# Two head groups accumulate their value products in one PSUM bank and share one drain

## The diff under test

Groups 0 and 1 accumulate in PV together, and so do groups 2 and 3. The weights of an odd group are read 16 columns further left, so that they begin with 16 of the zero columns of the neighbour in front, and its values and ones land in rows 16 to 24 of the band, while the even group adds zeros there. PV is drained twice in a step instead of four times. The items oT0 and oT2 are gone from the tables, oT1 and oT3 stay where they were; the reciprocal after each takes 32 elements a partition in place of 16, and two multiplications follow instead of one.

```diff
--- before.py
+++ after.py
@@ -62,14 +62,14 @@
 
 
 MISC = {1: ("m1", "attend"), 2: ("oT3", "finish"), 3: ("xoT", "finish"), 4: ("xT", "project"), 5: ("m2", "attend"),
-        6: ("out", "finish"), 7: ("oT0", "attend"), 8: ("q", "project"), 9: ("m3", "attend"), 10: ("k", "project"),
-        11: ("oT1", "attend"), 12: ("v", "prepare"), 13: ("m0", "prepare"), 14: ("oT2", "attend")}
+        6: ("out", "finish"), 8: ("q", "project"), 9: ("m3", "attend"), 10: ("k", "project"),
+        11: ("oT1", "attend"), 12: ("v", "prepare"), 13: ("m0", "prepare")}
 SHIFTS = {NB - 2: {8: "xs0", 11: "xs1", 15: "xs2"}, NB - 1: {2: "xs3", 7: "xs4", 11: "xs5", 13: "xs6"}}
 LEAD = 8
 CAUSAL_MISC = {0: ("oT3", "finish"), 1: ("m1", "attend"), 3: ("xoT", "finish"), 4: ("out", "finish"),
-               5: ("m2", "attend"), 6: ("oT0", "attend"), 7: ("v", "prepare"), 8: ("xT", "project"),
+               5: ("m2", "attend"), 7: ("v", "prepare"), 8: ("xT", "project"),
                9: ("m3", "attend"), 10: ("oT1", "attend"), 11: ("q", "project"), 12: ("k", "project"),
-               13: ("m0", "prepare"), 14: ("oT2", "attend")}
+               13: ("m0", "prepare")}
 OPENING = {10: ("xT", "project"), 11: ("q", "project"), 12: ("m0", "prepare"), 13: ("k", "project"),
            14: ("v", "prepare")}
 FIRST_STEP, LAST_STEP = -2, NB
@@ -184,7 +184,7 @@
         MS = sb("MS", [128, 2, NT, 2, MAX_PARTS, HG // 2], BF16)
         MT = sb("MT", [MAX_PARTS * HG, 2, T], BF16)
         OT = sb("OT", [128, T])
-        RL = sb("RL", [128, NT, HG])
+        RL = sb("RL", [128, NT, 2 * HG])
         XO = sb("XO", [128, NT, D])
         XOT = sb("XOT", [128, T])
         Y = sb("Y", [128, NT, D])
@@ -400,6 +400,13 @@
             GROUP_TURNS = 6 if causal else 8
             HALF = T // 2
 
+            PAIRS_OF_GROUPS = NG // 2
+
+            def values_of(b, t, g, j):
+
+                at = (g * HG + j) // share * 32 - g % 2 * 16
+                return VO[:, b % 2, t, :, :].rearrange("p h c -> p (h c)")[:, at:at + 32]
+
             def narrow(t):
 
                 return causal and t >= NT // 2
@@ -483,7 +490,7 @@
                     elif item[0:2] == "oT":
                         g = int(item[2])
                         ob = b - 1 if g == NG - 1 else b
-                        pe.wait_ge(S["ot_ready"], ob * NG + g + 1)
+                        pe.wait_ge(S["ot_ready"], ob * PAIRS_OF_GROUPS + g // 2 + 1)
                         for i in range(NT):
                             m = pe.transpose(PM[:, i * 128:(i + 1) * 128], OT[:, i * 128:(i + 1) * 128], ident)
                     elif item[0:2] == "zT":
@@ -523,12 +530,12 @@
 
                     g, t = divmod(u, NT)
                     pe.wait_ge(S["p_ready"], 2 * turn(b, u + 1))
-                    if t == 0 and (b, g) != (0, 0):
-                        pe.wait_ge(S["ot_ready"], b * NG + g)
+                    if t == 0 and g % 2 == 0 and (b, g) != (0, 0):
+                        pe.wait_ge(S["ot_ready"], b * PAIRS_OF_GROUPS + g // 2)
                     for j in range(HG):
-                        kv = (g * HG + j) // share
-                        m = pe.matmul(PV[32 * j:32 * j + 32, q0(t):T], VO[:, b % 2, t, kv, :],
-                                      P[:, u % 4, j, q0(t):T], start=(t == 0), stop=(t == NT - 1))
+                        m = pe.matmul(PV[32 * j:32 * j + 32, q0(t):T], values_of(b, t, g, j),
+                                      P[:, u % 4, j, q0(t):T], start=(t == 0 and g % 2 == 0),
+                                      stop=(t == NT - 1 and g % 2 == 1))
                     m.then_inc(S["pv_done"], 1)
 
                 def score_t(b, u, half, j):
@@ -712,10 +719,8 @@
                                     dst, src = P[:, u % 4, 2 * half + j, :], ONE_B[j][:, :]
                                 nc.scalar.activation(dst, src, ACT.Exp).then_inc(S["p_ready"], 1)
 
-                        if half == 0 and "attend" in st and t == 0 and g > 0:
-                            first = b == 0 and g == 1
-                            drain_group(b, g - 1, None if first else
-                                        misc_count(b, place(b, "oT3" if g == 1 else f"oT{g - 2}")))
+                        if half == 0 and "attend" in st and u == UNITS // 2:
+                            drain_group(b, 1, misc_count(b, place(b, "oT3")) if b else None)
                         if half == 0 and "finish" in st and u == 0:
                             drain_group(b - 1, NG - 1, misc_count(b, -1))
                         if half == 0 and u - 0.5 in plan(b):
@@ -808,15 +813,18 @@
 
                 def divide(b, ob, g, part):
 
-                    o = PM[:, :].rearrange("p (i h c) -> p i h c", i=NT, h=HG)
+                    o = PM[:, :].rearrange("p (i m c) -> p i m c", i=NT, c=16)
                     if part == 0:
                         nc.vector.reciprocal(RL[:, :, :], o[:, :, :, HD]).then_inc(S["rl_ready"], 1)
                     else:
-                        v.wait_ge(S["rl_ready"], ob * NG + g + 1)
-                        nc.vector.tensor_tensor(
-                            XO[:, :, g * HG * HD:(g + 1) * HG * HD].rearrange("p i (h d) -> p i h d", d=HD),
-                            o[:, :, :, 0:HD], RL[:, :, :].unsqueeze(3).to_broadcast([128, NT, HG, HD]),
-                            ALU.mult).then_inc(S["misc_free"], 1)
+                        v.wait_ge(S["rl_ready"], ob * PAIRS_OF_GROUPS + g // 2 + 1)
+                        for k in range(2):
+                            at = (g - 1 + k) * HG * HD
+                            ins = nc.vector.tensor_tensor(
+                                XO[:, :, at:at + HG * HD].rearrange("p i (h d) -> p i h d", d=HD),
+                                o[:, :, k::2, 0:HD], RL[:, :, k::2].unsqueeze(3).to_broadcast([128, NT, HG, HD]),
+                                ALU.mult)
+                        ins.then_inc(S["misc_free"], 1)
 
                 def read_item(b, u, part):
```

More of the change, by code:

```diff
@@ L1649, in value @@
             else:
-                pe.wait_ge(*((S2["ot_ready"], NB * NG) if b == 2 else (S2["p_ready"], 2 * NB * NG * 6)))
+                pe.wait_ge(*((S2["ot_ready"], NB * NG // 2) if b == 2 else (S2["p_ready"], 2 * NB * NG * 6)))
             for i in range(NT):
```

## What the kernel has to compute

```python
# first attention                                  # second: 4 key/value heads, causal
dot = jnp.einsum('bthd,bshd->bhts', q, kk)
att = jax.nn.softmax(dot, axis=-1)
out = jnp.einsum('bhts,bshd->bthd', att, v).reshape(b, t, k)
return jnp.einsum('btk,ok->bto', out, Wu) + bu
```

## Where the time went without the edit

| | before |
|---|---|
| median of 3 runs | 1091.53 us (1087.08 to 1092.92) |
| the profiled execution's own time | 1084.92 us |
| its span in the profile | 1083.1 us |
| TensorE busy (matmul) | 911.8 us, 84% |
| VectorE busy | 856.8 us, 79% |
| ScalarE busy | 704.3 us, 65% |
| GpSimd busy | 603.6 us, 56% |
| mean granted TensorE clock | 0.935 |

### Its profile

One profiled execution on the slowest core, in us unless ns is written; L12 is line 12 of the kernel. 1 busy time (PEld: TensorE's weight loads), 2 busy tenths in 40 slices (PEclk: granted clock), 3 DMA queues, 4 the chain that ended last, 5 costly groups with the idle time before them and its releaser, 6 DMA issues.

```text
span 1083.1 us, 20661 instructions
## 1 busy us (share of the span) xinstructions
PE 911.8 (84%) x7233; PEld 448.0 (41%) x7233; DVE 856.8 (79%) x1804; ACT 704.3 (65%) x1362; POOL 603.6 (56%) x747
## 2 busy tenths in 40 slices
PE   1699999999999999824999987799998898988771
PEld 0222333332323323213887764345454454444361
DVE  5788898988888798343778988779888989788566
ACT  1278887878787787703777762366666667766644
POOL 1424263858576553553115475768778666575345
PEclk9999999999999999966999997689999999999996
DMA  7464462727272712403788774224124123120002
GB/s 208 102 184 138 147 168 107 199 101 227 94 219 92 215 69 109 144 22 99 231 250 258 226 229 115 79 38 102 53 51 102 46 58 83 39 47 2 1 11 68
DMA packets 86927, 128.14 MB, mean 118 GB/s; under 512 B 12324, under 2 KB 59684, under 8 KB 85796
## 3 DMA queue, kind: packets, MB, share of 16 engines
q1 hardware_dynamic: 82728, 118.42, 37.7%
q0 software_dynamic: 4096, 8.40, 2.7%
HBM read 64.13 MB, written 62.13 MB: 117 GB/s over the span
## 4 chain that ended last, share of the span: by engine, by line
PE 31%; DVE 14%; POOL 5%; issue 2%; ACT 1%; DMA 0%; POOLq 0%; DVEq 0%; ACTq 0%; SPq 0%
DVE MX L780 5%; PE PS L584 5%; PE PV L530 4%; PE PS L1268 4%; PE PS L1270 3%; PE PS L1269 3%; PE PM L471 2%; PE PS L546 2%; DVE YM L291 2%; DVE stat L251 2%; PE PV L1279 1%; DVE HL L1391 1%; PE PV L1309 1%; PE PS L560 1%; POOL XNS L291 1%
## 5 line engine op out<-in xcount | busy, mean ns | idle before, releaser
L780 DVE TENSOR_REDUCE MX<-PS 128x2 f32<-128x1024 f32 (+2 forms) x448 | 504.5, 1139 | 100.0 <-PE PS L584 47.4
L713 ACT ACTIVATE arena<-PS 128x512 f32<-128x512 f32 (+1 forms) x896 | 459.5, 567 | 146.1 <-PE PS L550 60.3
L584 PE MATMUL PS<-ops 48*128 48x512 bf16 (+3 forms) x1024 | 290.3, 361 | 45.3 <-DVE MX L780 29.7
L530 PE MATMUL PV<-arena,VO 128*32 128x512 f32 (+3 forms) x2048 | 239.6, 541 | 1.2 <-ACT arena L713 1.2
L550 PE MATMUL PS<-ops 50*128 50x512 bf16 x512 | 168.8, 388 | 11.4 <-ACT arena L713 10.9
L584 PEld LDWEIGHTS PS<-ops 48*128 48x128 bf16 x1024 | 72.0, 96 | 241.1 <-issue 159.0
L546 PE MATMUL PS<-ops 50*128 50x512 bf16 (+1 forms) x384 | 124.9, 366 | 4.8 <-ACT arena L713 2.4
L272 POOL TENSOR_TENSOR ve<-mv,eps 128x4 f32<-128x4 f32 x47 | 12.7, 270 | 140.2 <-DVE mv L260 139.9
L1391 DVE TENSOR_TENSOR HL<-H,HH 128x512 fp32r<-128x512 f32 x92 | 70.4, 765 | 21.8 <-ACT HH L1335 20.2
L1368 POOL TENSOR_TENSOR ZL<-ZF,ZH 128x512 fp32r<-128x512 f32 x23 | 30.1, 1310 | 87.1 <-ACT ZH L1349 83.3
L1144 POOL DMA_INDIRECT grouped_rows<-ZB,SLOT x64 | 63.2, 987 | 19.5 <-issue 18.0
(11 more groups left out here) (192 smaller groups left out, 1735.2 us busy)
## 6 DMA issues: line engine op xcount, KB each, us to landing
WB<-expert_weights SPq DMA_DIRECT2D x46, 512.0 KB, 5.0
grouped_rows<-RT SPq DMA_DIRECT2D x80, 256.0 KB, 2.8
ops<-scratch_q SPq DMA_DIRECT2D x64, 192.0 KB, 4.9
expert_weights<-WST SPq DMA_DIRECT2D x8, 1024.0 KB, 7.1
scratch_q<-SPL SPq DMA_DIRECT2D x16, 384.0 KB, 2.6
ops<-scratch_k SPq DMA_DIRECT2D x32, 192.0 KB
ZTK<-grouped_rows SPq DMA_DIRECT2D x23, 256.0 KB, 4.4
grouped_rows<-YOUT SPq DMA_DIRECT2D x23, 256.0 KB, 4.4
```

The costliest lines, as they stand in the source:

```text
L530: m = pe.matmul(PV[32 * j:32 * j + 32, q0(t):T], VO[:, b % 2, t, kv, :], P[:, u % 4, j, q0(t):T], start=(t == 0), stop=(t == NT - 1))
L584: m = pe.matmul(bank[:, at:at + keys(i)], QO[r, b % 2, h // 2, i * 128:(i + 1) * 128], KO[r, b % 2, keys_at(h), 0:keys(i)], start=at == 0, ...
L713: nc.scalar.activation(dst, src, ACT.Exp).then_inc(S["p_ready"], 1)
L780: nc.vector.tensor_reduce(mx, src, AX.X, ALU.max).then_inc(S["a_free"], 1)
```

## Forecast, written ahead of the run

TensorE and VectorE were taken to alternate in holding the pace. Gains of 6.4 us in the first attention (8 steps of 0.8) and 8 us in the second (1.0 a step) sum to 14.4 us: 1077 us, range 1068 to 1086.

## On the chip

The edit saved 1.1% of the run time.

The changed kernel takes 1076.97 us (median of 4 runs, 1073.09 to 1080.99) against 1089.30 us for the kernel before on the same occasions (4 runs, 1086.04 to 1092.92). The ratio is 0.9889, with a 95% interval of 0.9858 to 0.9920: faster by 1.1%.

The account below looks back on a forecast made before the run.

Parts of the forecast that it names:

- TensorE and VectorE hold the pace by turns, and ScalarE's drains are off the path: Steady part of both attentions: TensorE fullest, VectorE close behind, two score buffers between; halved drains save 19 us off the path.
- 32 sets of transposes at 0.59 us are 18.9 us off the fullest engine, and most of that reaches the end: TensorE's queue before the next scores: sets go from 64 to 32, saving 18.9 us; not all reaches the end.
- Two hand-overs of the PM bank a step go away: Each step loses two PM hand-overs, like the one behind which the q projection waited 1.22 us for VectorE; no separate term.
- 0.8 us a step in the first attention, 1.0 us in the second: Gain taken per step: 6.4 us over the first attention's 8 steps, 8 us in the second, where VectorE has more room.
- 14.4 us in all: Whole kernel: 6.4 us from the first attention plus 8 us from the second, giving the 1077 us forecast.
- The other side: Wider reciprocal and paired multiplications hold PM, delaying maxima in 32 places by 0.5 us; about 1100 us; slower by over 0.5%: 0.03.
- The reciprocals as a whole: VectorE's reciprocals: 64 of 247 ns become 32, each twice as wide, saving some 6 us.

## Looking back

### Why the prediction came out, and which step of it failed

The time was forecast as 1077 us and measured as 1076.97 us, but mostly not for the reasons given, and that the two agree so closely is luck. The sum priced transposes that were worth nothing in the first attention and left out the wait that was worth most there. The eleven steps that the profiled pair times one against the other gained 12.2 us, where the sum took 9.8 for as many, and the stages beside them gave 5.8 back. It also took its 14.4 us from 1091.5 us, the median of three runs, where four runs of the kernel before give 1089.3 and the gain was 12.3.

- **TensorE and VectorE hold the pace by turns, and ScalarE's drains are off the path.** The first half holds: in the changed kernel the two were as full as before, 50.3 and 48.4 of 54 us in one stretch. The second is right in kind and a little off in size. With a ScalarE copy of about the same length put back where each left-out drain stood, a step of the first attention took 0.2 us more.
- **32 sets of transposes at 0.59 us are 18.9 us off the fullest engine, and most of that reaches the end.** This is the step that failed, wholly in the first attention and in part in the second. With those 32 sets alone put back on TensorE the kernel took 1076.1 us, against 1077.0 us without them, and six steps of the first attention, at full clock, 303.1 against 303.0 us. The next scores need a buffer that VectorE's maximum must free. Behind the transposes TensorE waited 0.34 us for it; without them it waits 0.93 us. An engine that is busy 93% of a stretch is not the limit at each place in it. In the second attention the sets do cost: in a step at full clock, 37.8 us with the sets alone back, 37.1 without, and 38.2 in the kernel before. But with the hand-overs kept and next to no transposes the same step took 38.1 us, so leaving out the transposes alone would have gained hardly anything there either.
- **Two hand-overs of the PM bank a step go away, "like the one for which the q projection stood 1.22 us".** The prediction named the main cause here and gave it no term of its own. An item here is the set of transposes of one head group with VectorE's division of it; the change leaves out two a step, those of the first and the third group. **In the first attention the gain is that wait:** the projection right behind the first item stood in TensorE's queue until VectorE had divided, and no scores went out meanwhile. In the trace nearly all of the 1.22 us is a maximum of 1.20 us that VectorE's program has between the reciprocal (228.16) and the multiplication (229.59) that frees the bank; no run moved it. With the hand-overs and divisions of both items back, and next to no transposes, six steps at full clock took 307.8 us; with the first item alone back 307.6 us; with the second item alone 303.2 us. The changed kernel has 303.0 us, and the kernel before 308.7 us. So it is one hand-over a step that counts, not two: behind the second item the next user of the bank comes three units later, and nothing waits. In the second attention, too, the second item alone was worth little (37.25 against 37.10 us in the step at full clock) and the first nearly all (38.04), but there its transposes and its hand-over are each enough for most of that. The Trainium skill states on its page "PSUM — Partial Sum Buffer", section "Engine vs sequencer instructions", that matmuls start and complete in program order; by that rule, scores stand behind a waiting projection, and the trace agrees: in the kernel before they left at 230.99, after a projection that waited 1.22 us and ran from 229.93.
- **0.8 us a step in the first attention, 1.0 us in the second.** For the first attention this was too small. At full clock a step of the first attention went from 52.1 to 50.8 us, 1.3 us: 1.1 us for the wait and 0.2 us for the drain. In the second, five steps went from 206.0 to 199.6 us in the two profiled executions, 1.3 us each, at a clock of 0.96 in both; but the clock moves within every kernel there, and the one step at full clock in both went from 38.2 to 37.1 us, so 1.1 us, close to the forecast. The projection that waited is v.
- **14.4 us in all.** The medians differ by 12.3 us. The steps alone would have given more: in the profiled pair 5.8 us were gained in six steps of the first attention, and the stage behind them gave 3.0 us back (84.7 to 87.7 us, clock 0.76 to 0.68); 6.4 us were gained in five steps of the second, and the stage ahead of it had given 2.9 us back (89.5 to 92.3 us) at nearly the same clock. The first loss goes with TensorE's clock, but not with the transposes: that stage took 84.7 us at 0.76 with the transposes alone back, and 84.8 us at 0.76 with the hand-overs back and hardly any transposes. What lowers the clock there stays open. Over the whole kernel the transposes may be worth something through the clock: the kernel with hand-overs and transposes took 1085.8 us at a mean clock of 0.932, the kernel with hand-overs and hardly any transposes 1095.1 us at 0.915. That the kernel slows by 9.3 us when 32 sets of four transposes become small ones, and the multiplications behind them read a constant, is measured. That the lower clock is the reason is argued, from the clocks and from the steps at full clock, which hardly differ (307.7 and 307.8 us, 38.2 and 38.1 us).
- **The other side: wider reciprocals and paired multiplications delay the maxima by 0.5 us each, 1100 us.** It did not happen. The reciprocal grew from 247 to 349 ns, and the steps became shorter all the same. The price and the time do not go together either: 32 times 0.5 us are 16 us, which added to 1091.5 would be 1107. The reciprocals as a whole lost 4.6 us (15.8 to 11.2), where the prediction took 6.

### What to carry to other kernels

Price what leaves an in-order engine by the wait that ends next on it, not by its own length: look at the instruction behind it, and if that one already waits for another engine, the time only turns into a longer wait. Where it waits for nothing the time is real, and one kernel can have both: the same 0.59 us were worth nothing in a step of the first attention and stood in full ahead of the next projection in the second. So put each part back alone, and also everything but that part: parts that hide each other do not add up (0.74 and 0.99 of 1.08 us). Where several items pass through one buffer in turn, look for the item whose user comes right behind it, and for what the reader's program does before it frees the buffer. The larger part of the gain here was one such wait a step, and with only that item left out (and the drains merged) the kernel already took 1080.1 us. A kernel's mean clock belongs in the comparison; judge a mechanism in a stretch where every variant had the full clock.

### What the runs showed of the hardware

- More work on TensorE went with a faster kernel. With items of four fp32 transposes the ten runs had a mean granted clock of 0.932 and a median of 1085.8 us; with one small bf16 transpose in each the seven runs had 0.915 and 1095.1 us. The same sign shows with one item back against both (0.921 and 1090.6 us; 0.932 and 1085.8 us), and between the changed kernel and the one with its transposes put back (0.925 and 0.934; 1077.0 and 1076.1 us), where the times do not differ. In that last pair and in the first the kernels differ in little else; the kernel with one item back was measured on another chip. The order is not perfect: the changed kernel, with no such transposes, had 0.925 in its four runs, above the 0.920 of the kernel with the second item alone. What made the clock fall in each case was not isolated.
- The page "TensorE: Matmul & The Clock Gate" of the Trainium skill, section "Part 4: PE-mode transpose", says that full clock does not engage for transpose-mode work, which is not counted as busy in the same way. If these fp32 transposes run in that mode, the put-back sets should not have raised the clock; the runs show the higher clock with them (0.932 against 0.915). Whether they run in that mode no trace here shows, so the two are not in conflict.
- A reciprocal of twice the elements took 1.4 times as long (349 against 247 ns), so the merged one saves 145 ns of VectorE for each pair (2 x 247 - 349).
